# DLRM tower on one core: gathers unrolled, pair relayout split between two queues, embedding transposes and top layers moved to other steps, an own end for the last tile

## The edit

The transposes of an embedding batch, with the copies that follow them, stand in the even step whose y0 needs the batch, in place of the odd step ahead of it. The SP and GpSimd programs are unrolled over the tiles, and GpSimd's small gate operation goes. Of the 28 relayout copies of a tile SP issues 21 and ScalarE 7 (at the end of step 2). The splitting of `zs`, Wl, its layer norm and the top layers move up: `zs_hi` and `zs_lo` from steps 6 and 7 to 5 and 6, Wl's first two parts from steps 0 and 1 of the tile after to 6 and 7 (its third from step 2 to 0), the transposes of z from step 5 to 2, top1 from steps 5 to 7 to steps 3 to 5, top2 and top3 to steps 6 and 7 of the same tile. The last tile has code of its own: copies on three queues with a semaphore for each chunk, and ScalarE and VectorE sharing the copies between the layers. Declarations of semaphores and constants are left out.

```diff
@@ constants
+LAST_MOVES = [(part, j) for part in sorted(PAIR_PARTS, key=lambda part: part[3]) for j in range(QUAD)]
+LAST_QUEUES = ["pool", "sp", "pool", "act", "sp", "pool", "sp", "pool"]
+LAST_ON = {name: [m for i, m in enumerate(LAST_MOVES) if LAST_QUEUES[i % len(LAST_QUEUES)] == name]
...
@@ SP
-                if exists(t - 1):
+                if earlier(t - 1):
 
                     sp.wait_ge(zt_ready, at_least(t * CHUNKS))
                     for p0, n_p, q0, cc, row in PAIR_PARTS:
                         n_q = PAIR_Q if cc < PAIR_CHUNKS else 2
                         part = 0 if cc < ZS_PARTS[0][1] else 1
-                        for j in range(QUAD):
-                            if not exists(t) and (j, cc) in LAST_ON_POOL:
-                                continue
+                        for j in range(ON_SP):
                             sp.dma_start(zs[1 - b][row:row + n_p * n_q, cc, 32 * j:32 * j + 32],
                                          zt[1 - b][32 * j + p0:32 * j + p0 + n_p, q0:q0 + n_q, :]
                                          ).then_inc(zs_in[1 - b][part], 16)
 
-            def pair(it):
-                for b in range(2):
-                    tile(it, b)
-
-            walk(sp, pair)
+            for t in range(TILES + 1):
+                tile(t // 2, t % 2)
+            sp.wait_ge(zt_ready, TILES * CHUNKS)
+            last_move(sp, LAST_ON["sp"], "sp")
             sp.wait_ge(y_ready, TILES)
             sp.dma_start(y, y_rows[:]).then_inc(y_out, 16)
             sp.wait_ge(y_out, 16)
@@ GpSimd
-            def tile(it, b):
-                t = tile_no(it, b)
-                if not exists(t):
-                    return
-
-
-                pool.wait_ge(gate_set, 1)
-                pool.wait_ge(idx_ready, at_least(t + 1))
-                pool.wait_ge(gate_passed, at_least(t))
-                nc.gpsimd.tensor_tensor(gate[:, 1:2], gate[:, 0:1], gate[:, 0:1], ALU.add).then_inc(gate_passed, 1)
+            for t in range(TILES):
+                b = t % 2
+
+                pool.wait_ge(idx_ready, t + 1)
                 for i in range(BLOCKS):
                     for h in range(2):
                         blk = h * BLOCKS + i
...
                             bass.IndirectOffsetOnAxis(ap=idx[:, b, blk:blk + 1], axis=0),
                         ).then_inc(rows_in[b][i], 16)
 
-            def pair(it):
-                for b in range(2):
-                    tile(it, b)
-
-            walk(pool, pair)
-
             pool.wait_ge(zt_ready, TILES * CHUNKS)
-            b = (TILES - 1) % 2
-            for p0, n_p, q0, cc, row in PAIR_PARTS:
-                n_q = PAIR_Q if cc < PAIR_CHUNKS else 2
-                part = 0 if cc < ZS_PARTS[0][1] else 1
-                for j in range(QUAD):
-                    if (j, cc) in LAST_ON_POOL:
-                        pool.dma_start(zs[b][row:row + n_p * n_q, cc, 32 * j:32 * j + 32],
-                                       zt[b][32 * j + p0:32 * j + p0 + n_p, q0:q0 + n_q, :]
-                                       ).then_inc(last_z_in[part], 16)
+            last_move(pool, LAST_ON["pool"], "pool")
@@ TensorE, step
-                if k % 2 == 1 and k < 7 and exists(t):
-                    embed_transposes(t, b, (k + 1) // 2)
-                if k == 7 and exists(t + 1):
-                    embed_transposes(t + 1, 1 - b, 0)
-
-                if k == 5 and exists(t - 2):
+                if k % 2 == 0 and exists(t):
+                    embed_transposes(t, b, k // 2)
+
+                if k == 2 and exists(t - 2):
                     pe.wait_ge(zn_ready, at_least(t - 1))
                     pe.wait_ge(y_ready, at_least(t - 2))
...
-                if k < 3 and exists(t - 2) and not (k == 0 and is_last(t - 2)):
-                    wl_matmul(t - 2, k)
-                if k == 3 and finishes(t - 3):
-                    top2_matmul(t - 3)
-                if k == 4 and finishes(t - 3):
-                    top3_matmul(t - 3)
-
-                if k >= 5 and exists(t - 2) and not is_last(t - 2):
-                    if k == 5:
+                if k == 0 and exists(t - 2):
+                    wl_matmul(t - 2, 2)
+                if k in (6, 7) and earlier(t - 1):
+                    wl_matmul(t - 1, k - 6)
+
+                if 3 <= k <= 5 and exists(t - 2):
+                    if k == 3:
                         pe.wait_ge(z_t_ready, at_least(t - 1))
                         pe.wait_ge(dense_m_in, at_least((t - 1) * 16))
                         pe.wait_ge(top_weights_in, 16 * TOP_LOADS)
                     for mo, kc in TOP1_STEPS[k]:
                         last = nc.tensor.matmul(p_mlp[:, mo * P:(mo + 1) * P], w1_sb[:, kc, mo * P:(mo + 1) * P],
                                                 top_in[:, kc, :], start=kc == 0, stop=kc == ZK + DK - 1)
-                    if k == 7:
+                    if k == 5:
                         last.then_inc(top1_mm, 1)
-
-                if k == 2 and is_last(t - 2):
-                    pe.wait_ge(dense_m_in, TILES * 16)
-                    pe.wait_ge(y0s_ready, TILES * CHUNKS)
-                    pe.wait_ge(n_ready, TILES * CHUNKS)
-                    top1_blocks(range(ZK, ZK + DK))
-                if k == 5 and is_last(t - 2):
-                    pe.wait_ge(z_t_ready, TILES)
-                    top1_blocks(range(ZK)).then_inc(top1_mm, 1)
-                if k == 6 and exists(t + 1):
+                if k == 5 and is_last(t - 1):
+                    last_dense()
+                if k == 6 and exists(t - 2):
+                    top2_matmul(t - 2)
+                if k == 7 and exists(t - 2):
+                    top3_matmul(t - 2)
...
@@ TensorE, after the steps
+            def last_tile():
+                pe.wait_ge(zn_ready, LAST)
+                for cc in range(ZQ):
+                    n = P if cc < PAIR_CHUNKS else EXTRA
+                    pe.wait_ge(last_lo_ready, cc + 1)
+                    for z, w in ((zs_hi, wl_hi), (zs_hi, wl_lo), (zs_lo, wl_hi)):
+                        last = nc.tensor.matmul(p_out[:], z[0:n, cc, :], w[0:n, cc, :],
+                                                start=cc == 0 and z is zs_hi and w is wl_hi,
+                                                stop=cc == ZQ - 1 and z is zs_lo)
+                last.then_inc(out_mm, 1)
+                pe.wait_ge(y_ready, LAST)
+                for kc in range(ZK):
+                    pe.wait_ge(last_zn_ready, kc + 1)
+                    nc.tensor.transpose(last_zt[kc][:, 0:P], zn[:, kc * P:(kc + 1) * P], ident_sb[:]
+                                        ).then_inc(last_z_tp, 1)
+                for kc in range(ZK):
+                    if kc == 1:
+                        pe.wait_ge(last_z_t_dve, 1)
+                    else:
+                        pe.wait_ge(last_z_t_act, 1 + kc // 2)
+                    for mo in range(TOP1 // P):
+                        last = nc.tensor.matmul(last_top1[mo][:, 0:P], w1_sb[:, kc, mo * P:(mo + 1) * P],
+                                                top_in[:, kc, :], start=False, stop=kc == ZK - 1)
+                        if kc == ZK - 1:
+                            last.then_inc(last_top1_mm, 1)
+                for kc in range(TOP1 // P):
+                    if kc % 2 == 0:
+                        pe.wait_ge(last_h1_act, kc // 2 + 1)
+                    else:
+                        pe.wait_ge(last_h1_dve, kc // 2 + 1)
+                    for mo in range(TOP2 // P):
+                        last = nc.tensor.matmul(last_top2[mo][:, 0:P], w2_sb[:, kc, mo * P:(mo + 1) * P],
+                                                h1[:, kc, :], start=kc == 0, stop=kc == TOP1 // P - 1)
+                        if kc == TOP1 // P - 1:
+                            last.then_inc(last_top2_mm, 1)
+                for kc in range(TOP2 // P):
+                    if kc == 0:
+                        pe.wait_ge(last_h2_act, 1)
+                    else:
+                        pe.wait_ge(last_h2_dve, 1)
+                    last = nc.tensor.matmul(p_mlp[0:1, 0:P], c("w3", kc), h2[:, kc, :],
+                                            start=kc == 0, stop=kc == TOP2 // P - 1)
+                last.then_inc(top3_mm, 1)
@@ ScalarE, step
-                if k % 2 == 1 and k < 7 and exists(t):
-                    embed_copy(t, (k + 1) // 2)
-                if k == 7 and exists(t + 1):
-                    embed_copy(t + 1, 0)
-                if k == 5 and exists(t - 2):
+                if k % 2 == 0 and exists(t):
+                    embed_copy(t, k // 2)
+                if k == 2 and exists(t - 2):
                     act.wait_ge(z_tp, at_least(t - 1))
...
-                if k == 0 and finishes(t - 3):
-                    h1_relu(t - 3)
-                if k == 3 and finishes(t - 3):
-                    h2_relu(t - 3)
-                if k == 7 and is_last(t - 1):
-                    h1_relu(TILES - 2)
-                    h2_relu(TILES - 2)
-
```

(169 more changed lines are left out.)

22 lines of the change are left out of this document (5 added, 17 removed).

## The computation

```python
e = stack([tbl_f[ids[:, f]] for f in range(26)], axis=1)        # (2048, 26, 64)
x = layer_norm(dense @ Wd.T, gd, bd)                            # (2048, 128)
y = layer_norm(einsum('bnd,ed->bne', e, Ws), gs, bs)            # "y0"
y = layer_norm(einsum('bne,pn->bep', y, Wsi), gsi, bsi)         # "y1"
T = concatenate([x[:, None, :], swapaxes(y, 1, 2)], axis=1)     # (2048, 33, 128)
Z = einsum('bnd,bmd->bnm', T, T)
Zflat = Z[:, TRIL_I, TRIL_J]                                    # 528 pairs
z = layer_norm(Zflat @ Wl.T, gl, bl) * mask                     # 512 wide, 384 used
h = concatenate([z, dense], axis=1)                             # 640
h = maximum(h @ W_top1 + b_top1, 0.0)                           # 512
h = maximum(h @ W_top2 + b_top2, 0.0)                           # 256
out = h @ W_top3                                                # (2048, 1)
```

## Baseline

| | us |
|---|---|
| median of 3 timed runs | 612.47 |
| lowest and highest of them | 611.85, 617.6 |
| span of the profiled execution | 608.9 |
| TensorE busy (matmuls) | 536.3 (88%) |
| VectorE, ScalarE, GpSimd busy | 456.9, 443.4, 405.4 |

### Profiler output for the unedited kernel

How to read it: one execution, slowest core, us unless ns; L and a number is a source line. 1 busy time by engine, 2 the same in 40 slices (tenths; PEclk the granted TensorE clock), 3 DMA queues, 4 the chain that set the end, 5 groups by cost and what they waited for, 6 DMA issues and landing times.

```text
span 608.9 us, 21126 instructions
## 1 busy us (share of the span) xinstructions
PE 536.3 (88%) x7518; PEld 468.3 (77%) x7518; DVE 456.9 (75%) x1472; ACT 443.4 (73%) x1882; POOL 405.4 (67%) x447
## 2 busy tenths in 40 slices
PE   2478878999999979998889979999799999999876
PEld 1367667888887968888778968979688888889665
DVE  4387789888897868799587866979588888798511
ACT  1476878887887768788668857888587888798432
POOL 5777777777777777777777777777775777700120
PEclk9986999999999979999899998999799999999899
DMA  7311222222222222323122221222222222201010
GB/s 227 99 25 30 40 58 41 57 36 45 51 46 48 49 51 39 59 36 59 31 46 52 42 57 30 47 49 45 53 37 54 36 43 51 46 16 21 18 29 1
DMA packets 72453, 28.96 MB, mean 48 GB/s; under 512 B 60205, under 2 KB 65293, under 8 KB 72111
## 3 DMA queue, kind: packets, MB, share of 16 engines
q0 software_dynamic: 13664, 13.79, 12.0%
q1 hardware_dynamic: 58704, 13.93, 11.2%
HBM read 21.89 MB, written 0.01 MB: 36 GB/s over the span
## 4 chain that ended last, share of the span: by engine, by line
PE 42%; POOL 23%; issue 12%; SPq 9%; DVE 6%; ACT 4%; DMA 2%; another core or an unknown queue 0%; POOLq 0%; DVEq 0%; ACTq 0%
POOL emb L352 23%; PE p_y L512 11%; SPq L323 9%; PE p_out L424 8%; PE p_y L523 7%; PE p_mlp L546 6%; PE p_z L485 4%; PE p_emb L383 2%; PE p_mlp L465 2%; DVE y0s L901 2%; ACT y0sq L689 2%; DMA zs<-zt 1%; DVE nbuf L917 1%; PE p_out L395 1%; DMA emb<-in_rows,idx_sb 1%
## 5 line engine op out<-in xcount | busy, mean ns | idle before, releaser
L352 POOL DMA_INDIRECT emb<-in_rows,idx_sb x416 | 395.8, 951 | 125.0 <-issue 123.6
L512 PE MATMUL p_y<-mix_sb,y0s 105*128 105x128 f32 x1024 | 149.7, 290 | 16.9 <-issue 12.2
L901 DVE SCALAR_TENSOR_TENSOR y0s<-p_y,r_sb,gs_sb 104x128 f32<-104x128 f32 x512 | 144.2, 345 | 4.5
L512 PEld LDWEIGHTS p_y<-mix_sb,y0s 105*128 105x128 f32 x1024 | 130.4, 199 | 21.7 <-issue 13.9
L689 ACT ACTIVATE y0sq<-p_y 104x128 f32<-104x128 f32 x512 | 134.6, 281 | 14.6 <-PE p_y L523 7.2
L884 DVE TENSOR_REDUCE v_sb<-y1sq 128x16 f32<-128x512 f32 x128 | 87.2, 682 | 49.8 <-ACT y1sq L682 44.9
L689 ACT ACTIVATION_READ_ACCUMULATOR y0sq<-p_y 104x1 f32 x512 | 108.5, 212 | 0.4
L682 ACT ACTIVATE y1sq<-p_y 128x512 f32<-128x512 f32 x128 | 77.5, 606 | 40.3 <-PE p_y L512 39.1
L917 DVE TENSOR_TENSOR nbuf<-p_y,r_sb 128x512 f32<-128x512 f32 x128 | 88.5, 691 | 0.0
L523 PE MATMUL p_y<-ws_hi,emb_hi 128*104 128x256 f32 x256 | 85.4, 334 | 1.9 <-DVE emb_lo L790 1.8
L546 PE MATMUL p_mlp<-top_in,w_sb 128*128 128x128 f32 x600 | 76.5, 279 | 1.4 <-ACT top_in L676 1.2
(11 more groups left out here) (98 smaller groups left out, 730.4 us busy)
## 6 DMA issues: line engine op xcount, KB each, us to landing
emb<-in_rows,idx_sb POOLq DMA_INDIRECT x416
zs<-zt SPq DMA_DIRECT2D x251, 16.0 KB
zs<-zt SPq DMA_DIRECT2D x186, 8.0 KB
dense_x<-in_dense SPq DMA_DIRECT2D x16, 128.0 KB, 2.5
top_in<-in_dense SPq DMA_DIRECT2D x16, 128.0 KB
wl_raw<-in_wl_pairs SPq DMA_DIRECT2D x1, 1280.0 KB, 6.1
w_sb<-in_w SPq DMA_DIRECT2D x1, 1280.0 KB, 9.2
w_sb<-in_w SPq DMA_DIRECT2D x1, 512.0 KB, 10.3
```

Of the source, the lines that this page charges most:

```text
L352: nc.gpsimd.indirect_dma_start(emb[b][:, i, h, :], None, rows, bass.IndirectOffsetOnAxis(ap=idx[:, b, blk:blk + 1], axis=0),).then_inc(row ...
L512: last = nc.tensor.matmul(p_y1[m][:, g * P:(g + 1) * P], y0s[m][:, g, :], mix_sb[:].rearrange("r j p -> r (j p)"), start=True, stop=True)
L901: last = nc.vector.scalar_tensor_tensor(y0s[m][0:ROWS, g, :], p_y0[m][0:ROWS, g * E:(g + 1) * E], r0[:, m, g:g + 1], gs_sb[:], ALU.mult, A ...
```

## A guess before measuring

The prediction took TensorE to set the pace, busy 536.3 of 608.9 us, so that new waits on it count. Sum: 612 + 137 - 20 - 8 + 24 = 745 us, range 690 to 800.

## Measured

New time over old: 1.604, so slower.

The changed kernel takes 981.2 us (median of 4 runs, 980.0 to 983.6) against 612.2 us for the kernel before: ratio 1.604, 95% interval 1.595 to 1.612. The forecast of 745 us (690 to 800) had the direction and fell 236 us short.

What follows compares the result with a forecast made beforehand.

Steps and rivals of the forecast that it cites:

- the 24 us for other new waits: top_in ahead of y1sq in step 2, h1 with top2, seven ScalarE DMA issues at about 0.6 us: half hidden, +24 us.
- the 137 us: Even steps, between y1 and y0: TensorE idles about 2.2 us for emb_lo in 62 steps, +137 us.
- The allowance of -20 us: Inside the loop: TensorE's existing idle time is partly swallowed by the new waits, estimated at -20 us.
- The second step that failed: TensorE's matmuls behind the waits: the prediction had no term for longer busy time or a lower clock.
- The kernel's end got shorter: Last tile's relayout: shorter queues and an end of its own were to save some 8 us.
- Nothing was gained on the gathers: GpSimd's gathers: faster ones buy nothing once TensorE is slower than GpSimd; no us in the sum.
- The prediction's rival: New wait falls into TensorE's existing waits for gathers and relayout, tail shrinks 15 us: about 595 us; chance of faster 0.07.

## Looking back

### Why the prediction was wrong in size

**The main cause of the 369 us.** The change puts an embedding batch's transposes and both its copies into the very step whose y0 matmuls need the batch, and on VectorE the low part comes after a sum that needs y1 of that step. TensorE's wait before y0 grew from 1.8 to 181.5 us. With the embeddings alone put back a step ahead the changed kernel took 796.5 us and not 981.2: 185 us, half of the loss. With that part alone added to the old kernel it took 763.0 us against 618.3, 145 us more. And with two VectorE instructions swapped, so that the low part no longer follows the sum, the changed kernel took 868.8 us: 112 us hang on that one place in VectorE's program.

**Where the forecast fell short.** By the two profiles the span grew by 370.8 us: 179.7 us more of waiting for the low part (forecast 137), 58.0 us more of TensorE's other idle time (forecast -4: the 24 us for other new waits, less 20 and 8 us that were to be gained), and 133.1 us more of TensorE's busy time with the same 7518 matmuls (forecast: nothing). Two steps failed, the 24 us and the busy time. One held, the 137 us: what the wait for the low part exceeds it by comes from ScalarE's issues, since with all copies on SP that wait is 132.6 us.

**The step that held: the wait before y0.** The prediction read 2.2 us of idle TensorE in each of 62 even steps from the timeline before, +137 us. With the embeddings alone moved in the old kernel the waits were 139.5 us in 64 places, 2.2 us each; in the changed kernel with no copies on ScalarE they were 132.6 us. The allowance of -20 us for idle time that gets swallowed fits the old kernel with the embeddings moved: span +152.1 us = waits for emb_lo +137.7, busy time +35.2, other idle time -20.8. These two profiles are of different chips, on which the old kernel's span differs by 7 us, so this last number is no better than that. In the changed kernel the other idle time grew, by 58.0 us.

**The first step that failed: "half hidden, +24 us" for all the other new waits.** By the prediction's own figures it was too small: seven issues of 0.6 us in 15 tiles are 63 us, and half of that is 31.5 us for the issues alone. And little was hidden: in the programs the wait for zn and ScalarE's issues stand ahead of the instructions that feed the next y0.

- With the embeddings ahead and no copies on ScalarE, what was left of the change still took 737.8 us against 606.4: 131 us. The largest wait there is that of the z transposes for zn (the normalised z), 66.9 us, 4.5 us a tile. The prediction priced top_in in that step, and not the wait for zn before it: VectorE normalises z at the end of step 1, behind y0s and nbuf, while TensorE stands at the head of step 2. Moving the z transposes behind y0 brought 32 us (705.8), and they still waited 41.8 us there. The h1 to top2 and h2 to top3 chains wait 26 us (12.1 + 14.3; 3 us in the kernel before), and Wl, now closer to the copies, waits 18.1 us for its low part zs_lo (3.9 before).
- ScalarE's seven DMA issues: the prediction had 0.6 us each, the trace shows 5.27 us for seven in one tile, 0.75 each. All of it lies ahead of a y1sq, and the next y0 that needs an emb_lo waits 5.34 us where 1.87 to 2.0 is usual. With all 28 copies on SP the wait for emb_lo was 132.6 us and not 181.5, and the changed kernel took 919.6 us, 62 us less; with the embeddings already ahead the same move was worth 59 (796.5 to 737.8).

Undone one after the other, the three parts share the loss so: 185 us (embeddings), 59 us (issues), 131 us (the rest). The first two are differences between chips on which the old kernel took 612.2, 618.3 and 606.4 us, so they are good to some 10 to 15 us; the third is of one chip.

**The second step that failed, a missing term: the clock.** The prediction had waits only, with matmuls of the same length behind them. The mean granted clock fell from 0.963 to 0.793, and the same 7518 matmuls were busy 669.4 us in place of 536.3: 133 us, more than half of the 236 us by which the forecast fell short. Behind a wait of 5.34 us the y0 matmuls started 0.21 us apart, with a granted clock of 0.50, the 1.2 GHz level, and in a busier stretch 0.12 us apart, at 0.95, nearly all of it 2.4 GHz. With matmuls put into the waits whose result nobody reads, on the same data path, the clock was 0.949, the y1 matmuls were as short as before (busy 146.2 us; 149.7 before, 182.4 in the changed kernel) and the kernel took 913.1 us, 68 us less. The 68 us (less some 10 us at most, as the two kernels were timed on different chips) are the least that the clock cost, since the added matmuls were busy for 201.3 us and took away only 142 us of idle time. This cuts across the three parts: each of them brought waits, and the waits slower matmuls. It is not so of every wait: in the old kernel with the embeddings alone moved, seven of the eleven waits of some 2 us between 300 and 420 us left the clock at 1.00, and its mean was 0.923. The clock is also part of why the embeddings' place costs 185 us in the changed kernel and 145 in the old one: taking it out of the changed kernel shortened the busy time by 74 us (669.4 to 595.1), adding it to the old one lengthened it by 35 (536.3 to 571.5).

The Trainium skill, "TensorE: Matmul & The Clock Gate", section "What's actually happening", has the array at one of two levels by how busy it has lately been, and the starts 0.21 and 0.12 us apart agree. Of the slow matmuls at the start of a kernel it says: "For modeling, the ramp penalty is <1% of a typical kernel span". That is one ramp. Here the clock falls anew in every tile (about step 2 of four tiles in a row, 363 to 370, 419 to 426, 482 to 489 and 544 to 549 us, it was 0.55, 0.50, 0.50 and 0.50), and by the run with the added matmuls it cost some 60 to 70 of 981 us at the least, 6 to 7%.

**What was right but small.** The kernel's end got shorter, as forecast: from the last copy out of Z to the end the kernel takes 28.7 us against 32.9, so 4 us and not 8. Nothing was gained on the gathers, as forecast; they take 0.95 us each before and after.

The prediction's rival, a time of about 595 us because the new wait falls into time in which TensorE would have waited for gathers and relayout, did not hold: the old kernel had 72.6 us of idle TensorE in all, 11.0 of them for gathers.

**Open.** The share of each of the closer layers, of the unrolled programs and of the last tile's code within the 131 us was not tried one by one, beyond the 32 us of the z transposes. How much of the 133 us of longer busy time belongs to which wait was not separated either.

### What to carry to other kernels

When work is moved closer to its consumer in a software pipeline, write down, for each engine, what stands before it in program order in that step, and follow the chain back to TensorE's own last instruction: here a chain that started and ended on TensorE within one step, with nothing placed in between, was idle time in full (139.5 us in 64 steps), however little each engine was loaded. Do not call a wait half hidden without naming the work that hides it: at the head of a step the z transposes waited 66.9 us, and behind y0, where other work ran first, still 41.8 us. And price idle TensorE twice, once as the wait and once as the matmuls at the lower clock that can follow: here 238 us of idle time came with 133 us of longer busy time.

### What the hardware showed that I had not expected

- Added matmuls whose result nobody reads made the changed kernel faster: 1488 more of them in TensorE's waits, 68 us less, clock 0.949 in place of 0.793.
- A DMA issue holds ScalarE for some 0.7 us (4.7 to 5.3 us for seven copies of 8 to 16 KB); SP needed 0.64 us each for the last tile's ten (6.37 us). The Trainium skill, "DMA: Bandwidth & Descriptors", section "Issuing engines are not separate DMA queues", says that issuing on several engines saves only the sequencer's time to initiate, "which is usually small relative to the DMA itself". Here ScalarE's copies land 2.4 us (16 KB) and 3.8 us (8 KB) after their issue, by part 6 of the profile's page after, so one issue is the smaller part, as the skill has it, but seven in a row take longer than one landing, and on a computing engine they stand in the way of its work.
- TensorE waits about 5 us for nothing that the profile names, 4 times (19.6 us in all, "issue" in its waits after); before there were 12.2 us in 7 such waits at y1. After, they come 123 us apart (before the matmuls at 341.9, 464.7, 587.8 and 710.7 us), once in every two tiles, which is one pass of the loop over pairs of tiles. What it is was not tried.
